# One order table per engine, attentions in mixed sequence, and PSUM banks without roles

**Profiler page.** The page is one execution under the profiler, slowest core; times in us unless marked ns, Lnnn a source line. Parts: engine busy times, 40 slices in busy tenths (PEclk is TensorE's granted clock), DMA queues, the critical chain, the costliest instruction groups (busy, mean ns, idle before and its releaser), DMA issues.

```text
span 560.6 us, 11962 instructions
## 1 busy us (share of the span) xinstructions
PE 460.6 (82%) x4446; PEld 337.3 (60%) x4446; DVE 265.6 (47%) x706; ACT 244.4 (44%) x537; POOL 232.4 (41%) x382
## 2 busy tenths in 40 slices
PE   0557688787988989998878877988888988989996
PEld 0533456465756657676656645756556655669885
DVE  0523724554756556553564465655456555511112
ACT  0122232444465555554543534555455554575220
POOL 5242525763746353445555438454223324052000
PEclk9985877798999999998998898999899999999999
DMA  8733612423343433355223313335331222000001
GB/s 209 174 99 93 167 38 65 121 57 100 86 119 110 105 107 84 93 175 130 73 63 84 97 28 103 105 102 143 102 110 45 63 65 68 18 4 1 18 17 34
DMA packets 74787, 48.71 MB, mean 87 GB/s; under 512 B 38968, under 2 KB 71696, under 8 KB 74728
## 3 DMA queue, kind: packets, MB, share of 16 engines
q1 hardware_dynamic: 64580, 37.82, 26.2%
q10 hardware_dynamic: 10148, 10.11, 6.2%
HBM read 17.27 MB, written 0.93 MB: 32 GB/s over the span
## 4 chain that ended last, share of the span: by engine, by line
PE 59%; DVE 15%; DMA 8%; POOL 6%; issue 6%; SPq 3%; ACT 2%; ACTq 0%; POOLq 0%; DVEq 0%
PE bank L575 9%; DVE nmax L943 9%; PE bank L581 7%; PE bank L526 7%; DMA q_stack<-nm_t 6%; PE bank L481 6%; PE bank L500 5%; PE bank L645 5%; PE bank L598 5%; PE bank L635 4%; PE bank L547 3%; PE bank L535 2%; POOL x_norm L1151 2%; SPq L883 1%; DVE ctx_norm L1042 1%
## 5 line engine op out<-in xcount | busy, mean ns | idle before, releaser
L943 DVE TENSOR_REDUCE nmax<-bank 112x1 f32<-112x375 f32 x256 | 127.7, 541 | 139.3 <-PE bank L500 139.2
L713 ACT ACTIVATE prob<-bank 125x448 f32<-125x448 f32 (+1 forms) x224 | 119.7, 543 | 122.3 <-PE bank L481 113.4
L500 PE MATMUL bank<-k_stack,q_stack 96*128 96x375 bf16 x256 | 73.7, 339 | 17.8 <-DVE nmax L943 8.6
L481 PE MATMUL bank<-q_stack,k_stack 99*128 99x112 bf16 x768 | 70.7, 218 | 16.2 <-DMA q_stack<-nm_t 13.4
L481 PEld LDWEIGHTS bank<-q_stack,k_stack 99*128 99x128 bf16 x768 | 49.7, 100 | 39.6 <-DMA q_stack<-nm_t 17.1
L575 PE MATMUL bank<-ctx_t,wkv 128*128 128x375 f32 x128 | 59.4, 597 | 2.8 <-ACT ctx_t L734 1.8
L500 PEld LDWEIGHTS bank<-k_stack,q_stack 96*128 96x128 bf16 x256 | 25.3, 101 | 55.3 <-DVE nmax L943 34.9
L1145 POOL TENSOR_SCALAR x_veps<-x_mv 112x1 f32<-112x1 f32 x32 | 7.3, 229 | 108.6 <-DVE x_mv L937 108.1
L581 PE MATMUL bank<-wkv,ctx_t 128*125 128x256 f32 x192 | 51.3, 406 | 0.0
L526 PE MATMUL bank<-prob,v_tokens 125*17 125x112 f32 x1536 | 51.1, 267 | 0.1
L1156 POOL CAST k_parts<-k_rest 128x375 bf16<-128x375 f32 x32 | 15.9, 497 | 81.7 <-DVE k_rest L993 81.7
(11 more groups left out here) (114 smaller groups left out, 734.2 us busy)
## 6 DMA issues: line engine op xcount, KB each, us to landing
k_stack<-k_parts SPq DMA_DIRECT2D x192, 93.8 KB, 2.2
q_stack<-job_part SPq DMA_DIRECT2D x144, 56.0 KB, 2.0
ctx_tokens<-in_ctx_dram ACTq DMA_DIRECT2D x14, 375.0 KB
k_self_stack<-job_part SPq DMA_DIRECT2D x48, 56.0 KB, 2.5
late_space<-in_L_xcond_mlp_w_dram ACTq DMA_DIRECT2D x2, 1024.0 KB, 5.8
late_space<-in_L_xcond_ada_w_dram SPq DMA_DIRECT2D x1, 1536.0 KB, 6.2
gate_self<-gate_rows SPq DMA_DIRECT2D x8, 112.0 KB, 3.2
k_self_stack<-gate_rows SPq DMA_DIRECT2D x1, 896.0 KB, 6.1
```

Of the source, the lines that this page charges most:

```text
L481: last = pe.matmul(sh.score_t[n % 2][:, j * T:(j + 1) * T], keys, sh.q_all[:, b, o:o + T], start=True, stop=True)
L500: last = pe.matmul(bank[:, 0:L], sh.q_all[0:DEEP, b, place(k) * T:place(k) * T + P], sh.k_st[i % 2][0:DEEP, k, 0:L], start=True, stop=True)
L713: act.activation(sh.prob[n % NPROB][0:rows, :], sh.score_t[n % 2][0:rows, 0:GH * T], ACT.Exp, scale=SCALE).then_inc(sg.exp_done, 1)
L943: dve.tensor_reduce(sh.nmax[i % 2][:, place(k):place(k) + 1], sh.score[n % 2][0:T, 0:L], AX_X, ALU.max, negate=True).then_inc(sg.max_done, 1)
```

**Old kernel.**

| what | value |
|---|---|
| time, median of 3 runs | 560.78 us (558.12 to 564.99) |
| span of the profiled execution | 560.6 us |
| TensorE matmul busy | 460.6 us (82%) |
| VectorE, ScalarE, GpSimd busy | 265.6, 244.4, 232.4 us |
| TensorE's share of the chain that ended last | 59% (VectorE 15%, DMA 8%, GpSimd 6%) |
| row maxima on VectorE (256 of 541 ns) | 127.7 us |
| exponentials on ScalarE (224 of 543 ns) | 119.7 us |

**Task.**

```python
# L0: cross attention with adaptive norms of tokens and context
xq, xkv = ada_ln(x, cond, Wss_q), ada_ln(ctx, cond, Wss_kv)     # eps 1e-5, silu(cond) @ W + b gives scale and bias
x = x + softmax_attention(xq @ Wq + bq, *split(xkv @ Wkv + bkv)) @ Wp + bp
# L1: self attention, cross attention, MLP
shift_a, scale_a, gate_a, shift_m, scale_m, gate_m = split(silu(cond) @ ada_w + ada_b, 6)
h = layer_norm(x) * (1 + scale_a) + shift_a                     # eps 1e-6
x = x + (mha(*split(h @ qkv_w + qkv_b, 3)) @ self_o_w + self_o_b) * gate_a
h = layer_norm(x, norm2_g, norm2_b)
x = x + mha(h @ q_w + q_b, *split(ctx @ kv_w + kv_b)) @ cross_o_w + cross_o_b
h = layer_norm(x) * (1 + scale_m) + shift_m
x = x + (gelu(h @ mlp_w1 + mlp_b1) @ mlp_w2 + mlp_b2) * gate_m
```

**Patch.**

- Each engine (TensorE, VectorE, ScalarE, GpSimd, SyncE's queue) follows one fixed list of operations, written out. In TensorE's list `@n` is the bank.
- The attentions run in the sequence `SEQ`, which mixes the stages; norms and transposes follow `LN_ORDER`.
- Six banks are shared by all fills, first scores, values and tails; two stay with the transposed scores.
- There are four key stacks (two before), five slots of queries and three of self keys (eight of each before), three slots of values, contexts and transposed tokens. A key stack is filled by 6 DMAs of both halves (12 before). The context is normalised in place.
- Weights have places of their own and are reordered by GpSimd; the vector biases come in as rows of 128, and TensorE transposes them; the silu is taken after its transpose, and ScalarE loads its exponential table by a first dummy activation.
- Values are computed in groups of three units (two for self attention) instead of one at a time.
- All DMAs but the conditioning vector and the bias rows are issued by SyncE, the maxima, the contexts and the weights too.

```diff
+N_KST, N_V, N_Q, N_SELF, N_PROB, N_XT, N_CTX, N_GATE, N_BANK = 4, 3, 5, 3, 6, 3, 3, 2, 6
+SEQ = [0, 3, 1, 4, 2, 8, 9, 10, 5, 11, 16, 7, 6, 17, 13, 12, 18, 14, 19, 15, 20, 22, 21, 23]
+LN_ORDER = [0, 3, 1, 4, 2, 8, 9, 10, 5, 11, 16, 7, 6, 17, 24, 13, 12, 18, 25, 14, 19, 15, 26, 20, 22, 27, 21, 23, 28, 30, 29, 31]
-    MAX_AT[i_] = [(i_ - 1, k // 2) for k in range(H)]
-    CHAIN_AT[i_], N_AT[i_] = (i_ - 1, 8), (i_ - 1, 9)
+PE_ORDER = """
+H0@0 M0@1 M1@2 T0@3 T0.1@4 G0@5 X0@0 K0@5 Q0@1 K0.1@2 X1@3 V0@4 X3@0 V0.1@1 Q1@5 Q3@3 T3@2 T3.1@4 K3@0 K3.1@1 V3@5
+V3.1@3 T1@2 T1.1@4 F0@0 F0.1@5 F0.2@1 F0.3@3 F0.4@2 F0.5@0 F0.6@4 F0.7@5 F0.8@1 F0.9@3 F0.10@2 F0.11@0 F0.12@4 F0.13@5
...
+F17.3@3 P7.1 S7.7 S7.8 F17.4@0 F17.5@5 F17.6@4 F17.7@1 S7.9 F17.8@3 P7.2 S7.10 S7.11 F17.9@0 F17.10@5 F17.11@4 S6
...
+SP_ORDER = """
+l0 c0 l2 l19 l1 l3 c3 o1 o3 o2 l4 l20 c1 c4 l5 l10 l12 Q0 K0 l7 l21 l13 l22 Q3 Q1 K3 l14 l6 c5 c2 o4 c16 N0 l8 K1 Q2
+l9 N3 K4 Q4 l11 N1 c7 K2 N4 Q8 Z8 N2 c6 N8 Q9 Z9 K5 l15 l16 l17 l18 c17 G0 N9 g8 g9 Q10 Z10 K16 g10 Q5 c18 c19 Q11 N10
...
-    sh.score, sh.score_t, sh.pv, sh.cx, sh.tb = bank[0:2], bank[2:4], bank[4], bank[5:7], bank[7]
+    sh.bank, sh.score_t = bank[0:N_BANK], bank[N_BANK:8]
...
+    def take(f):
+        if USE[f] == 0:
+            pe.wait_ge(sg.bank_zero, BANK[f] + 1)
+        else:
+            pe.wait_ge(sg.free[BANK[f]], USE[f])
+        return sh.bank[BANK[f]]
...
+    def load_keys(i):
...
         for t, w in enumerate(TERMS_K):
-            sp.dma_start(sh.k_st[i % 2][t:DEEP:NTERM, m * HC:(m + 1) * HC, 0:L], sh.kp[i % 2][:, w, m, :]).then_inc(sg.k_in[i % 2][m], 16)
+            sp.dma_start(sh.k_st[ci % N_KST][t:DEEP:NTERM, :, 0:L], sh.kp[ci % 2][:, w, :, :]).then_inc(sg.k_in[ci % N_KST], 16)
...
+    def load_maxima(i):
+        wait_read(sp, sg, ("N", i, 0))
+        sp.dma_start(sh.q[DEEP:AUG, POS[i] % N_Q, 0:H * T].rearrange("a (h n) -> a h n", n=T), sh.nm_t[POS[i] % 2][:, :]).then_inc(
+            sg.nm_in[POS[i] % 2], 16)
...
+def load_rows(eng, sh, sem, ins, rows):
+    for name, count in rows:
+        at = ROW_AT[name]
+        eng.dma_start(sh.rows[at:at + count, :], ins[name].rearrange("(k p) -> k p", p=P)).then_inc(sem, 16)
...
-        dve.tensor_tensor(e[:, :], sh.cond[0][:, :], e[:, :], ALU.mult).then_inc(sg.silu_step, 1)
+        dve.tensor_tensor(sh.silu_t[:, :, :].rearrange("p k b -> p (k b)"), sh.bank[BANK[f]][:, 0:CH * B], sh.silu_e[:, :],
+                          ALU.mult).then_inc(sg.silu_step, 1)
...
     def wide_bias(i):
         if i == 0:
-            pool.wait_ge(sg.brow_in, 16 * 7)
+            wait_read(pool, sg, ("G", 0, 0))
...
+    act.activation(sh.warm[:, :], sh.warm[:, :], ACT.Exp).then_inc(sg.warm_set, 1)
+    load_rows(act, sh, sg.rows_early_in, ins, ROWS[:4])
```

More of the change, by code:

```diff
@@ L156, in each @@
[L156 to L172, removed]
@@ new lines, with tokens, ranks @@
+"""
+def tokens(text):
+    found = []
+    for word in text.split():
+        what, _, bank = word.partition("@")
+        i, _, n = what[1:].partition(".")
+        found.append((what[0], int(i), int(n or 0), int(bank) if bank else None))
+    return found
+PE_LIST, DVE_LIST, ACT_LIST, POOL_LIST, SP_LIST = (tokens(t) for t in (PE_ORDER, DVE_ORDER, ACT_ORDER, POOL_ORDER, SP_ORDER))
+def ranks(order):
+    count, found = {}, {}
+    for kind, i, n, _ in order:
+        found[kind, i, n] = count.get(kind, 0)
+        count[kind] = found[kind, i, n] + 1
+    return found
@@ new lines @@
+POS = {i: a for a, i in enumerate(SEQ)}
+CROSS = [i for i in SEQ if cross(i)]
+SELF = [i for i in SEQ if not cross(i)]
+CI = {i: k for k, i in enumerate(CROSS)}
+SI = {i: k for k, i in enumerate(SELF)}
+UNIT0 = {}
+unit_ = 0
+for i_ in SEQ:
+    UNIT0[i_] = unit_
+    unit_ += units(i_)
+UNITS = unit_
+GROUPED = {i: 3 if cross(i) else 2 for i in SEQ}
+UNIT_GROUP = [GROUP_NO[i, u // GROUPED[i]] for i in SEQ for u in range(units(i))]
+LN_AT = {p: k for k, p in enumerate(LN_ORDER)}
+XT_ORDER = [p for p in LN_ORDER if p < NA]
@@ L233 @@
+XT_AT = {p: k for k, p in enumerate(XT_ORDER)}
+JOBS = [(kind, p, 0) for p in XT_ORDER for kind in ("Q", "Z")[:1 if cross(p) else 2]]
+JOB_NO = {f: j for j, f in enumerate(JOBS)}
+L0_CTX = [i for i in CROSS if i < B]
+MLP_BATCHES = [p - NA for p in LN_ORDER if p >= NA]
 MODS = [1.0, 0.0, 1.0, 0.0, 0.0, 1.0, 0.0, 1.0]
@@ L317, in allocate @@
[L317 removed]
+    sh.rows, sh.rows_p = sb("bias_loaded", [N_ROWS, P]), sb("bias_ordered", [N_ROWS, P])
+    sh.bias = sb("bias_channels", [P, 2, N_ROWS])
     sh.bvw = sb("bias_values_wide", [P, CH, T])
     sh.bo = sb("bias_rows", [T, 4, C])
[L320 to L321 removed]
+    sh.cond, sh.silu_t = sb("cond", [B, C]), sb("silu_t", [P, CH, B])
+    sh.silu_e, sh.silu_d = sb("silu_e", [P, CH * B]), sb("silu_d", [P, CH * B])
@@ new lines, in signals, with wait_filled, wait_read, by_dimension @@
+    return sg
+def wait_filled(eng, sg, *fills):
+    eng.wait_ge(sg.filled, max(FILL_NO[f] for f in fills) + 1)
+def wait_read(eng, sg, *fills):
+    last = {}
+    for f in fills:
+        last[BANK[f]] = max(USE[f] + 1, last.get(BANK[f], 0))
+    for bank, count in last.items():
+        eng.wait_ge(sg.free[bank], count)
+def by_dimension(to, source):
+    return to.rearrange("p (m d h) -> p m d h", d=D, h=HC), source.rearrange("p (m h d) -> p m d h", d=D, h=HC)
+def tensor_program(pe, sh, sg):
+    def take(f):
[4 more added lines that the diff above has]
+        return sh.bank[BANK[f]]
+    def conditioning(f):
+        pe.wait_ge(sg.cond_in, 16)
+        pe.wait_ge(sg.ident_set, 2)
+        bank = take(f)
+        for k in range(CH):
+            last = pe.transpose(bank[:, k * B:(k + 1) * B], sh.cond[:, k * P:(k + 1) * P], sh.ident[0:B, 0:B])
+        last.then_inc(sg.filled, 1)
+    def biases(f):
+        pe.wait_ge(sg.rows_done, 1)
+        bank = take(f)
+        pe.transpose(bank[:, 0:N_ROWS], sh.rows[:, :], sh.ident[0:N_ROWS, 0:N_ROWS])
+        pe.transpose(bank[:, N_ROWS:2 * N_ROWS], sh.rows_p[:, :], sh.ident[0:N_ROWS, 0:N_ROWS]).then_inc(sg.filled, 1)
+    def modulation(f):
+        g = f[1]
+        pe.wait_ge(sg.silu_step, 3)
+        pe.wait_ge(sg.w_in[("wss_kv", "wss_q")[g]], 16)
+        bank = take(f)
+        for m in range(2):
+            for k in range(CH):
+                o = (m * CH + k) * B
+                for kk in range(CH):
+                    last = pe.matmul(bank[:, o:o + B], sh.wss[:, g, kk, m * C + k * P:m * C + (k + 1) * P], sh.silu_t[:, kk, :],
+                                     start=kk == 0, stop=kk == CH - 1)
+        last.then_inc(sg.filled, 1)
+    def ada_modulation(f):
+        pe.wait_ge(sg.silu_step, 3)
+        pe.wait_ge(sg.w_in["wada"], 32)
+        bank = take(f)
+        if f[1] == 0:
+            for m in range(4):
@@ new lines, in ada_modulation, with value_bias, context_transposed @@
+        last.then_inc(sg.filled, 1)
+    def value_bias(f):
+        i = f[1]
+        pe.wait_ge(sg.w_in[f"wo{i}"], 16)
+        pe.wait_ge(sg.wide_done, POOL_NO["w", i, 0] + 1)
+        bank = take(f)
+        for c in range(CH):
+            last = pe.matmul(bank[0:T, 0:C], sh.bvw[:, c, :], sh.wo[i][:, c, :], start=c == 0, stop=c == CH - 1)
+        last.then_inc(sg.filled, 1)
+    def context_transposed(f):
+        _, i, n = f
+        if i < B:
+            pe.wait_ge(sg.xnc_done, NT * (DVE_NO["n", i, 0] + 1))
+        else:
+            pe.wait_ge(sg.ctx_in[CI[i] % N_CTX], 16 * (CI[i] // N_CTX + 1))
+        bank = take(f)
+        for t in range(NT):
+            last = pe.transpose(bank[:, t * KT:(t + 1) * KT], sh.ctx[CI[i] % N_CTX][:, t, n * P:(n + 1) * P], sh.ident[0:KT, 0:KT])
+        last.then_inc(sg.filled, 1)
@@ new lines, in keys, with token_values @@
+    def keys(f):
+        _, i, n = f
+        wait_read(pe, sg, ("T", i, 0), ("T", i, 1))
+        if f in PE_FIRST:
+            pe.wait_ge(sg.staged, POOL_NO["t", STAGED.index("wk0" if i < B else "wk2"), 0] + 1)
+        bank = take(f)
+        w = sh.wkv[i // B]
+        for c in range(CH):
+            last = pe.matmul(bank[:, 0:L], w[:, c, n * P:(n + 1) * P], sh.ct[CI[i] % 2][:, c, :], start=c == 0, stop=c == CH - 1)
+        last.then_inc(sg.filled, 1)
+    def token_values(f):
+        _, i, n = f
+        wait_read(pe, sg, ("T", i, 0), ("T", i, 1))
+        if f in PE_FIRST:
+            pe.wait_ge(sg.w_in["wv0" if i < B else "wv2"], 16)
+        bank = take(f)
+        for t in ((0, 1) if n == 0 else (2,)):
+            for c in range(CH):
+                last = pe.matmul(bank[0:KT, (t % 2) * C:(t % 2 + 1) * C], sh.ct[CI[i] % 2][:, c, t * KT:(t + 1) * KT],
+                                 sh.wkv[i // B][:, c, C:2 * C], start=c == 0, stop=c == CH - 1)
+        last.then_inc(sg.filled, 1)
@@ new lines, in tokens_transposed, with projection @@
+    def tokens_transposed(f):
+        p = f[1]
+        pe.wait_ge(sg.xn_done, POOL_NO["L", p, 0] + 1)
+        bank = take(f)
+        for c in range(CH):
```

(237 more changed lines are left out.)

1465 lines of the change are left out of this document (567 added, 898 removed), and 3 rows, old and new, of the table CROSS.

**Forecast.** The prediction took TensorE to bound the kernel nearly everywhere, so the gain was about its holes: 560.8 us less 12 (start), 7 (clock) and 23 (middle) gives 519 us, 8 times in 10 between 496 and 543 us.

**Effect.** The edit saved 12.2% of the run time.

The changed kernel takes 494.11 us (median of 4 runs, 492.87 to 494.99) against 560.88 us: a ratio of 0.8783, 95% interval 0.873 to 0.8837. In some of the later sets of runs single executions took over 1.5% longer than the fastest of the same kernel; ratios and intervals leave these slow ones out, the medians in us do not.

A forecast was written before the change was run, and what follows sets the result against it.

The forecast's parts named there:

- the start: Before TensorE's first instruction: transposing before the silu, 512-byte bias rows and a preloaded exponential shorten the chain, saving 12 us.
- the clock: First two stretches, granted clock 0.85 and 0.84: a denser start gets back half of 14 us of matmul time, 7 us.
- the middle: TensorE's waits for the maxima's split (21.2 us) and transfer (13.4 us): free banks and interleaved attentions fill two thirds, 23 us.
- The end: The MLP at the kernel's end is packed already, so it gains nothing.
- The way to a loss, maxima behind weights on one queue: SyncE's single load queue: maxima and query parts queue behind weights; five extra microseconds in some eight attentions, about 562 us.

**Why the prediction was wrong.**

The kernel became faster as forecast, with TensorE's holes as the place, but the forecast of 519 us (496 to 543) was 25 us too high. The sum of the prediction was 12 us from the start, 7 us from the clock and 23 us from the middle. The two profiled executions differ by 68.5 us, and this is where they lie (a hole is time in which TensorE runs no matmul):

| where | forecast, us | measured, us |
|---|---|---|
| holes in the first 84 us | 12 | 7.6 |
| holes after 84 us | 23 | 35.7 |
| matmul time lost at the lower clock | 7 | 8.8 |
| busy time counted at the upper clock | nothing | 16.4 |

**The steps that failed** are two terms. The middle was mis-sized: it counted only the waits for the maxima's split and for their transfer, 21.2 + 13.4 us, and let two thirds go. And the sum was "about TensorE's holes": the busy time of the same matmuls was put at nothing, and it fell by 16.4 us at equal clock.

**The main cause** of the gain is where the changed lists put the maxima's transpose on TensorE: away from the last first score, behind matmuls of neighbouring attentions. With nothing but the split moved up by 0 to 2 places on VectorE and the transpose moved up from 4 to 14 places behind the last first-score matmul to 0 to 3, the changed kernel took 560.9 us instead of 494.1. Its 22 waits for the split cost 50.5 us, against 0.3 us in the changed kernel. In all, holes grew by 40.9 us, and the lower clock that came with them cost the other 26.6 us of the span. Without this placing the mixed sequence, the free banks and the new start together are worth some 4 us (560.9 against 565.2 for the kernel before in the same session). In the old order one other place was tried, with the transpose one unit later: the kernel before took 596.0 us instead of 563.9 in the same session, since the wait moved to the transfer of the maxima (33.4 us against 13.4).

**The middle, forecast at 23 us.** From 84 us on the holes fell from 63.0 to 27.3 us. The two named waits gave 18.4 us of that (29.0 to 10.6), somewhat less than forecast. The other 17.3 us came from waits that the prediction left out. Among them, from 84 us on: first scores waiting for VectorE to read a bank (9.2 us before; after, they wait 6.2 us for something that the profile doesn't name) and transposes waiting for a token norm (7.4 us before, none listed after).

**Busy time, put at nothing.** TensorE's granted clock has two levels in the traces, 1.0 and 0.5. The table takes half of the busy time at the lower one off the whole, which leaves what the work would take at the upper one; a stretch is busy time without a hole.

| kernel | busy, us | of it at the lower clock | counted at the upper clock | TensorE's stretches |
|---|---|---|---|---|
| kernel before | 460.6 | 59.7 | 430.8 | 153 |
| the same, transpose one unit later | 475.1 | 92.1 | 429.1 | 146 |
| new program, old order, two stacks, banks with roles | 496.2 | 138.4 | 427.0 | 157 |
| the same, banks in turn | 488.7 | 142.4 | 417.4 | 95 |
| changed kernel, split and transpose put back | 462.1 | 96.7 | 413.7 | 75 |
| changed kernel | 435.5 | 42.2 | 414.4 | 56 |

Within a program and its banks this count hardly moves, however long the holes are: 40.9 us more holes in the changed kernel with split and transpose put back, and a count that is 0.7 us lower. It moves where the number of stops does, and the pair that differs in banks alone has 9.6 us for 62 stops. An estimate from rows gives the same size: a first score alone takes 0.32 us and one more in a row adds 0.16, so a stop behind one shows about 0.16 us, and 97 stops fewer make 16 us. That the latency behind the last matmul of a stretch is the whole of it is argued from this and not shown. Some stops under 0.3 us may be records that are missing in the trace.

**The start, forecast at 12 us.** TensorE's first matmul did move from 18.0 to 2.7 us, but by 84 us only 7.6 us of that was left. The first attention's maxima, 10.5 KB, stood on the one load queue behind weights and contexts of over 2 MB: their packets started 11.7 us after their issue, and TensorE lost 9.8 us in one wait. Its first transposed scores came at 74.5 us, later than the 72.9 us of before.

**The clock, forecast at 7 us from a denser start.** The size was nearly right, by luck. In the first 140 us, where the prediction had put it, the clock gave back 3.3 us (33.2 and 26.6 us busy at the lower level), and in the first 84 us nothing (a mean of 0.84 against 0.83). The rest came later.

**The end, forecast at nothing.** The MLP takes 60.4 us from its first matmul to the end (58.0 before), with a last tail among its matmuls. Right.

**The way to a loss, maxima behind weights on one queue.** It was put at five microseconds in some eight attentions and about 562 us (519 + 40 is 559). At the size feared it happened once, at the start. From 84 us on all waits for this transfer come to 10.3 us, of which one is 5.4. With the attentions one after the other and three key stacks the changed program took 596.4 us, 38.8 us of it in waits for the maxima's transfer and 30.7 in waits for their split. The new start, resident weights and bias rows therefore don't bring the gain by themselves.

**Banks without roles.** Alone, in the old order with two key stacks, they brought no time that can be told from the spread (687.2 with roles, 686.3 without, both held up by transfers), but they took 9.6 us off TensorE's busy time at equal clock. What they are worth in the mixed order wasn't measured. Waits for the split cost 21.2 us in the kernel before, with two banks for first scores, and 50.5 us in the mixed order with six shared ones and the transposes put back; that the banks are the reason is argued and not shown.

**Still open.** The price of the sequence that mixes stages, apart from the distance, was not isolated: the runs with the old sequence also changed slots and placing. Runs with three key stacks for four took 490.9 to 499.9 us and decide nothing.

**What to carry to other kernels.**

Read the distance, in matmuls of the critical engine, between each result of another engine and its use, on both sides of a chain such as maximum, split, transpose, transfer and use. If the sum of the two distances is too short, moving the middle step only moves the wait, and more work has to come between them, here that of another attention. When sizing waits that will go, count three things: their length, the clock that comes back with them (here 27 us of busy time with 41 us of holes), and their number, since each stop also shows the latency of the matmul ahead of it (some 0.16 us here). On a queue shared by weights and small urgent transfers, look at what is issued in the microseconds ahead of each urgent one.

**What was not expected of the hardware.**

- Busy time isn't constant for the same matmuls: 435.5 us in the changed kernel and 462.1 us with the transposes moved back. All of the difference is the clock: one transposed-score matmul took 213 ns at the upper level and 299 ns at the lower, and its mean was 217 and 223 ns.
- Holes of up to 4 us, spread over the kernel, cost clock as well: the mean granted clock was 0.946 with 0.3 us of waiting for the split and 0.893 with 50.5 us of it, in lists that differ in nothing else. In the kernel before, the clock fell to its lower level eight times after 100 us, and no stop there was longer than 2.6 us.
- The clock can fall without a stop. In the changed kernel it went from 1.0 to 0.5 at 114.7 us, after 16.7 us in which TensorE was busy for 16.5; the last 3 us of them were matmuls of 8 columns each (a 128x128 weight against 128x8).
- A transfer of 10.5 KB took 14 us from its issue to the matmul that needed it, with over 2 MB issued on its queue in the 5 us ahead of it. For 11.7 of these 14 us none of its packets had started.
